# Sparse attention and mixture of experts in one kernel: batch 0's k-th score is found from PSUM with a fused selection, its fallback check is made from the count, and GpSimd's weight subtractions change places

### Which function is being tuned?

```python
sim   = (ctx @ Wq.T).heads . (ctx @ Wk.T).heads / (sqrt(16) * 4)     # 256 x 256 per batch
thr   = top_k(sim, 76).values[:, -1:]                               # the 76th largest of each row
A     = sigmoid(sim) * (sim >= thr)
A     = (A + A.T) / 2
x1    = x + (1 - g) * LN(x) + g * A                                  # g = sigmoid(gamma_raw)
z     = LN(x1)
s     = softmax(z @ gate.T); weights, idx = top_k(s, 2)              # 8 experts, 2 of them weigh
y     = sum_e comb[e] * (silu(z @ w1[e].T) * (z @ w3[e].T)) @ w2[e].T
sh    = (silu(z @ ws1.T) * (z @ ws3.T)) @ ws2.T                      # the shared expert
out   = x1 + y + sh
```

### Which lines change?

In batch 0 the scores stay in PSUM, one bank per tile, and are read there by statistics, Tanh, counting, dropping and masking; the first copy of q is ScalarE's and that of k VectorE's, ahead of gamma's Tanh. In all batches the number of rows whose rank lies in the window is formed from the count, ahead of the rounds, and the k-th value is selected by one fused instruction per tile that compares, multiplies and sums. The fallback leaves its last eight maxima where that selection reads them. The lists of the engines are reordered: batch 0's branch stands between its first two rounds with norm1(1) ahead of it; on GpSimd, lower_up(2), lower_up(3) and lower_down(1) stand behind norm2(0), and lower_up0 comes over from VectorE; ScalarE and TensorE take copies, parts and projections in another order.

```diff
@@ -154,8 +155,12 @@
         ps_y = pb("ps_y")
         ps_qk = [ps_h[0], ps_h[1], ps_u[0], ps_a]
-        ps_sim = [ps_b, ps_y, ps_h[0], ps_h[1]]
-
+        ps_first = [ps_c, ps_y]
+        ps_sim = [None, ps_b, ps_h[0], ps_h[1]]
+
+
+        def hits_at(b):
+            return (ps_a if b == 0 else ps_c)[0:1, 0:1]
         ctx0_in = sem("ctx0_in")
         ctx_in = sem("ctx_in")
...
@@ -275,6 +284,12 @@
                 nc.gpsimd.tensor_tensor(dn_lo[:, a:z_], dn_raw[:, a:z_], dn_hi[:, a:z_].bitcast(F32),
                                         ALU.subtract).then_inc(dn_lo_ready, 1)
+            def lower_up0():
+
+                pool.wait_ge(w_hi, 1)
+                nc.gpsimd.tensor_tensor(up_lo[:, 0], up_raw[:, 0], up_hi[:, 0].bitcast(F32),
+                                        ALU.subtract).then_inc(up_lo0_ready, 1)
+
             def norm1(b):
                 pool.wait_ge(stats1_ready, b + 1)
...
@@ -367,19 +382,20 @@
             deviation0()
             norm1(0)
             sigmoid(0)
+            lower_up0()
             lower_up(1)
-            lower_up(2)
-            lower_up(3)
-            lower_down(1)
             norm2(0)
             first_pivot(1)
+            lower_up(2)
+            second_pivot(1)
             sigmoid(1)
+            lower_up(3)
+            first_pivot(2)
+            lower_down(1)
+            exps(0)
+            lower_up(4)
             sigmoid(2)
-            second_pivot(1)
-            first_pivot(2)
-            lower_up(4)
             first_pivot(3)
-            exps(0)
             norm1(1)
             second_pivot(2)
             low_g(0, 0)
...
@@ -430,6 +446,16 @@
                 nc.scalar.activation(up_hi[:, a:z_], up_raw[:, a:z_], ACT.Copy).then_inc(w_hi, 1)
                 nc.scalar.activation(dn_hi[:, a:z_], dn_raw[:, a:z_], ACT.Copy).then_inc(w_hi, 1)
+            def copy_q0():
+                act.wait_ge(qk_ready, 1)
+                nc.scalar.activation(qkT[0][:, 0, :], ps_qk[0][0:DC, 0:N], ACT.Copy).then_inc(qk_copied, 1)
+
+            def tanh_first():
+                for t in range(T):
+                    act.wait_ge(first_stats, t + 1)
+                    last = nc.scalar.activation(sig[0][:, t, :], ps_first[t][:, 0:N], ACT.Tanh, scale=SIM_SCALE / 2)
+                last.then_inc(tanh_ready, 1)
+
             def copy_qk(b):
                 act.wait_ge(qk_ready, b + 1)
                 for a in range(2):
...
@@ -439,7 +465,7 @@
             def copy_scores(b):
                 v = ps_sim[b][:, :].rearrange("p (t n) -> p t n", t=T)
                 for t in range(T):
-                    act.wait_ge(sim_ready, b + 1)
+                    act.wait_ge(sim_ready, b)
                     nc.scalar.activation(scores[b][:, t, :], v[:, t, :], ACT.Copy).then_inc(sim_copied, 1)
                 nc.scalar.activation(sig[b][:, :, :], v, ACT.Tanh, scale=SIM_SCALE / 2).then_inc(tanh_ready, 1)
...
@@ -509,21 +535,21 @@
+            copy_q0()
+            tanh_first()
             tanh_gamma()
-            copy_qk(0)
-            copy_scores(0)
+            copy_qk(1)
+            copy_qk(2)
+            upper_parts(0)
+            copy_qk(3)
+            copy_scores(1)
+            upper_parts(1)
             upper_gate()
-            upper_parts(0)
-            copy_qk(1)
-            upper_parts(1)
-            copy_qk(2)
-            copy_scores(1)
+            copy_scores(2)
+            upper_parts(2)
+            copy_scores(3)
             round_pick()
-            upper_parts(2)
-            copy_scores(2)
             upper_parts(3)
-            copy_qk(3)
-            copy_scores(3)
             high_z(0)
             balance_scores(1)
             upper_parts(4)
...
@@ -592,10 +618,24 @@
                 dve.wait_ge(x_in[b], 16)
                 stats(x_sb[:, b], st1[b], mv1[b], stats1_ready)
+            def copy_k0():
+                dve.wait_ge(qk_ready, 1)
+                nc.vector.tensor_copy(qkT[0][:, 1, :], ps_qk[0][DC:2 * DC, 0:N]).then_inc(k0_copied, 1)
+
+            def first_score_stats():
+
+                for t in range(T):
+                    dve.wait_ge(first_sim, t + 1)
+                    nc.vector.bn_stats(st0[0][:, t, :], ps_first[t][:, 0:N]).then_inc(first_stats, 1)
+                dve.wait_ge(first_stats, T)
+                for t in range(T):
+                    last = nc.vector.bn_aggr(mv0[0][:, t, :], st0[0][:, t, :])
+                last.then_inc(stats0_ready, 1)
+
             def score_stats(b):
                 for t in range(T):
-                    dve.wait_ge(sim_copied, T * b + t + 1)
+                    dve.wait_ge(sim_copied, T * (b - 1) + t + 1)
                     last = nc.vector.bn_stats(st0[b][:, t, :], scores[b][:, t, :])
                 link(last)
                 for t in range(T):
...
@@ -607,23 +647,40 @@
                 dve.wait_ge(pivot0_ready, 1)
                 link(nc.vector.scalar_tensor_tensor(pivot[0][:, :], dev[0][:, :], FIRST_PIVOT, mv0[0][:, :, 0],
                                                     ALU.mult, ALU.add))
-                for t in range(T):
-                    last = nc.vector.tensor_scalar(over[:, t, :], scores[0][:, t, :], pivot[0][:, t:t + 1], 0.0,
+                dve.wait_ge(tanh_ready, 1)
+                for t in range(T):
+                    last = nc.vector.tensor_scalar(over[:, t, :], ps_first[t][:, 0:N], pivot[0][:, t:t + 1], 0.0,
                                                    ALU.is_gt, ALU.add, accum_out=count[:, t:t + 1])
                 link(last)
                 link(nc.vector.scalar_tensor_tensor(first_delta[:, :], count[:, :], float(AIM), step[0][:, :],
                                                     ALU.subtract, ALU.mult))
                 nc.vector.tensor_tensor(pivot[0][:, :], pivot[0][:, :], first_delta[:, :], ALU.add).then_inc(pivot_ready, 1)
+            def scores_of(b, t):
+                return ps_first[t][:, 0:N] if b == 0 else scores[b][:, t, :]
+
             def drop_above(b):
                 dve.wait_ge(pivot_ready, b + 1)
                 for t in range(T):
-                    last = nc.vector.tensor_scalar(over[:, t, :], scores[b][:, t, :], pivot[b][:, t:t + 1], 0.0,
-                                                   ALU.is_gt, ALU.add, accum_out=count[:, t:t + 1])
-                link(last)
-                link(nc.vector.scalar_tensor_tensor(left[:, :, :], over[:, :, :], LOWEST, scores[b][:, :, :],
-                                                    ALU.mult, ALU.add))
+                    nc.vector.tensor_scalar(over[:, t, :], scores_of(b, t), pivot[b][:, t:t + 1], 0.0,
+                                            ALU.is_gt, ALU.add, accum_out=count[:, t:t + 1]).then_inc(count_ready, 1)
+                dve.wait_ge(count_ready, T * (b + 1))
+                nc.vector.tensor_scalar(not_over[:, :], count[:, :], float(TOPK - 1), None, ALU.is_le)                    .then_inc(dve_self, 1)
+                done[0] += 1
+                mid_mark = done[0]
+                for t in range(T):
+                    nc.vector.scalar_tensor_tensor(left[:, t, :], over[:, t, :], LOWEST, scores_of(b, t),
+                                                   ALU.mult, ALU.add).then_inc(dve_self, 1)
+                    done[0] += 1
+                    near_mark[t] = done[0]
+                    if t == 0:
+                        dve.wait_ge(dve_self, mid_mark)
+                        if b >= 1:
+                            dve.wait_ge(hits_ready, b)
+                        nc.vector.scalar_tensor_tensor(in_window[:, :], count[:, :], float(TOPK - WINDOW),
+                                                       not_over[:, :], ALU.is_ge, ALU.mult,
+                                                       accum_out=hit[:, :]).then_inc(hit_ready, 1)
             def take_near(b, r):
...
@@ -635,58 +692,61 @@
                         done[0] += 1
                         near_mark[t] = done[0]
                 for t in range(T):
-                    if r > 0:
-                        dve.wait_ge(dve_self, near_mark[t])
+                    dve.wait_ge(dve_self, near_mark[t])
                     nc.vector.max(near[:, t, 8 * r:8 * r + 8], left[:, t, :]).then_inc(dve_self, 1)
                     done[0] += 1
                     near_mark[t] = done[0]
             def pick_kth(b):
-                dve.wait_ge(dve_self, near_mark[T - 1])
-                dve.wait_ge(above_ready, 1)
-                link(nc.vector.tensor_tensor(place[:, :, :], above[:, :, :],
-                                             count[:, :].unsqueeze(2).broadcast_to([P, T, WINDOW]), ALU.is_equal))
-                if b >= 1:
-                    dve.wait_ge(hits_ready, b)
-                nc.vector.tensor_reduce(hit[:, :], place[:, :, :], axis=mybir.AxisListType.XY, op=ALU.add)\
-                    .then_inc(hit_ready, 1)
-                last = nc.vector.tensor_tensor(kth_pick[:, :, :], near[:, :, :], place[:, :, :], ALU.mult)
+                if b == 0:
```

(100 more changed lines are left out.)

### What did one profiled run look like?

One profiled execution on the slowest core, in us unless ns is written; L12 is line 12 of the kernel. 1 busy time (PEld: TensorE's weight loads), 2 busy tenths in 40 slices (PEclk: granted clock), 3 DMA queues, 4 the chain that ended last, 5 costly groups with the idle time before them and its releaser, 6 DMA issues.

```text
span 133.2 us, 2475 instructions
## 1 busy us (share of the span) xinstructions
PE 120.8 (91%) x858; PEld 108.0 (81%) x858; DVE 93.7 (70%) x292; ACT 45.9 (34%) x99; POOL 83.8 (63%) x117
## 2 busy tenths in 40 slices
PE   5999999274979969999999999999999999999990
PEld 5676679164979849799999989999998999999990
DVE  0068999589899958899968999795887544153522
ACT  3139795017534134143103432410343313233210
POOL 7506999329899899589788848782374256232500
PEclk9999999999999999999999999999999999999999
DMA  2899940000000000000002000000200000020002
GB/s 66 216 341 304 381 161 0 2 5 0 2 0 0 0 7 2 0 0 0 5 2 79 0 0 5 2 0 0 79 5 0 0 7 0 0 79 0 0 5 79
DMA packets 5902, 6.11 MB, mean 46 GB/s; under 512 B 704, under 2 KB 5312, under 8 KB 5888
## 3 DMA queue, kind: packets, MB, share of 16 engines
q1 hardware_dynamic: 5520, 5.90, 13.7%
q10 hardware_dynamic: 368, 0.04, 0.2%
HBM read 4.89 MB, written 1.05 MB: 45 GB/s over the span
## 4 chain that ended last, share of the span: by engine, by line
PE 61%; DVE 23%; POOL 4%; issue 4%; DMA 4%; DVEq 1%; ACT 1%; ACTq 0%
PE ps_y L1054 18%; PE ps_h L1029 16%; PE ps_u L1029 15%; PE ps_c L1044 5%; DMA gamma_sb<-in_gamma 4%; DVE near L640 3%; DVE left L633 2%; DVE place L648 2%; DVE lgx L741 2%; DVE kth_pick L654 2%; PE ps_b L941 2%; DVE over L622 1%; PE ps_a L959 1%; DVE left L625 1%; PE ps_b L971 1%
## 5 line engine op out<-in xcount | busy, mean ns | idle before, releaser
L343 POOL TENSOR_TENSOR g_lo<-gc,g_hi 128x512 fp32r<-128x512 f32 (+1 forms) x19 | 22.2, 1173 | 20.2 <-ACT g_hi L490 20.2
L479 ACT ACTIVATE sil<-ps_h 128x512 f32<-128x512 f32 (+1 forms) x20 | 11.0, 551 | 35.4 <-PE ps_h L1029 35.4
L1054 PE MATMUL ps_y<-dn_hi,g_hi 128*128 128x256 f32 x72 | 21.4, 297 | 0.6 <-POOL g_lo L343 0.6
L1054 PE MATMUL ps_y<-dn_lo,g_hi 128*128 128x256 f32 x72 | 20.1, 279 | 0.0
L1054 PE MATMUL ps_y<-dn_hi,g_lo 128*128 128x256 f32 x72 | 20.0, 278 | 0.0
L490 ACT ACTIVATE g_hi<-gc 128x512 fp32r<-128x512 f32 (+1 forms) x19 | 11.0, 583 | 19.0 <-DVE gc L797 16.2
L928 PEld LDWEIGHTS ps_u<-ident 128*128 128x128 f32 x82 | 13.9, 258 | 4.2 <-issue 2.6
L928 PE MATMUL ps_u<-ident 128*128 128x128 f32 x82 | 15.8, 357 | 1.6 <-POOL ident L350 1.6
L797 DVE TENSOR_TENSOR gc<-prod,ps_c 128x512 f32<-128x512 f32 x15 | 10.2, 680 | 9.5 <-PE ps_c L1044 9.5
L1029 PE MATMUL ps_h<-z_hi,up_hi 128*128 128x256 f32 x72 | 15.1, 291 | 1.0 <-DVE gc L782 1.0
L1054 PEld LDWEIGHTS ps_y<-dn_hi,g_hi 128*128 128x128 f32 x72 | 13.5, 188 | 2.0 <-issue 0.8
(11 more groups left out here) (139 smaller groups left out, 254.7 us busy)
## 6 DMA issues: line engine op xcount, KB each, us to landing
x_sb<-in_x SPq DMA_DIRECT2D x4, 256.0 KB, 5.9
up_raw<-in_w1t SPq DMA_DIRECT2D x4, 256.0 KB, 5.9
up_raw<-in_w3t SPq DMA_DIRECT2D x4, 256.0 KB, 6.0
dn_raw<-in_w2t SPq DMA_DIRECT2D x4, 256.0 KB, 6.4
out_x<-fin SPq DMA_DIRECT2D x4, 256.0 KB, 2.1
ctx_sb<-in_ctxT SPq DMA_DIRECT2D x1, 192.0 KB, 4.6
up_raw<-in_ws1t SPq DMA_DIRECT2D x1, 128.0 KB, 4.2
up_raw<-in_ws3t SPq DMA_DIRECT2D x1, 128.0 KB, 4.1
```

The costliest lines, as they stand in the source:

```text
L343: nc.gpsimd.tensor_tensor(g_lo[i % 3][:, :w], gc[i % 2][:, :w], g_hi[i % 3][:, :w].bitcast(F32), ALU.subtract).then_inc(glo_ready, 1)
L479: nc.scalar.activation(sil[i % 2][:, :w], ps_h[i % 2][:, :w], ACT.Silu).then_inc(silu_ready, 1)
L1054: last = nc.tensor.matmul(ps_y[:, t * D:(t + 1) * D], g[i % 3][:, tok], w[:, e, :], start=(s == 0 and t == 0 and m == 0), stop=(s == SLOTS ...
```

### How fast was the old version?

| | |
|---|---|
| time, median of 3 (lowest to highest) | 136.52 us (135.07 to 137.39) |
| the profiled execution's own time, its span | 135.0 us, 133.2 us |
| busy over the span: TensorE, VectorE, ScalarE, GpSimd | 120.8, 93.7, 45.9, 83.8 us |
| granted TensorE clock | 1.00 throughout |
| TensorE busy in 24-30, 30-36, 36-42, 42-48, 48-54, 54-60 us | 3.36, 4.32, 4.97, 5.05, 5.64, 5.85 of 6 us |
| GpSimd busy in the same stretches | 1.48, 5.28, 5.77, 5.29, 5.67, 3.81 of 6 us |
| TensorE busy in 60-130 us | 69.92 of 70 us |

### What did the forecast say?

The end was taken to follow batch 1's normalised rows, timed by GpSimd: 5.9 us added work less 3.3 gained makes rs 2.6 later, VectorE absorbs 0.3; 136.5 + 2.3 = 138.8 us, 8 in 10 between 135.8 and 141.0.

### Did it help?

The kernel now needs 3.1% more time.

| | before | after |
|---|---|---|
| time, median of 10 (lowest to highest) | 136.53 us (135.07 to 137.39) | 140.61 us (139.05 to 141.07) |
| ratio to before, 95% interval | | 1.0306 [1.0249, 1.0362] |
| profiled execution: its time, its span | 135.0, 133.2 us | 139.13, 137.3 us |
| busy: TensorE, VectorE, ScalarE, GpSimd | 120.8, 93.7, 45.9, 83.8 us | 124.7, 91.2, 45.2, 83.9 us |
| granted TensorE clock, mean of the span | 1.00 | 0.963 |

A forecast was written before the change was run, and what follows sets the result against it.

The forecast's parts named there:

- What bounds the kernel: Past 56 us TensorE is busy almost without a gap, so the end moves with the arrival of batch 1's normalised rows.
- Batch 0's gain of 3.3 us: Batch 0's chain: earlier threshold search and faster selection, less the count's wait and norm1(1), bring masks and norm2(0) 3.3 us earlier.
- 5.9 us more work in GpSimd's full stretch: GpSimd, batch 0's second variance to batch 1's rs: two weight subtractions of 2.33 us and one of 1.25 enter.
- from rs to the end: Batch 1's rs comes 2.6 us later, VectorE's work ahead of z absorbs some 0.3, so the end comes 2.3 us later.
- The strongest way to the other side: TensorE at its faster pace, count not waiting, batch 0 gaining 5 us, GpSimd recovering another 1.5 us: 135.8 us.
- the selection's 4 us: Batch 0's fused selection, with GpSimd idle meanwhile, should take 0.5 us instead of 4.8.

### Why was the prediction right in its mechanism and short in its size?

The main cause of the slowdown: three weight subtractions of GpSimd were moved from a stretch in which it idled into one in which it had no idle time, and that stretch ends with what TensorE waits for. With the kernel before and GpSimd's new order alone the time was 143.33 us, 5% over before. With the changed kernel and only the three subtractions put back ahead of batch 0's second norm it was 137.28 us (before beside it 136.24), so that about 3 of the 4.1 us are gone; with five unread products at the head left out as well it was 136.93 us, a ratio of 1.0041 [0.998, 1.0102], no measurable difference, but the shorter head alone brings batch 0's scores 0.8 us forward.

The forecast was 138.8 us, in a range from 135.8 to 141.0; the measured 140.61 us is 1.8 us above the one and just inside the other. In what follows, rs is batch 1's inverse deviation, which GpSimd makes; z is batch 1's normalised rows, which VectorE makes of it for TensorE; g_lo is the lo part of an expert's gated values, which GpSimd makes for TensorE's down products.

- **What bounds the kernel: right.** The forecast was that the end follows the moment at which z reaches TensorE. z came 3.98 us later and the span grew by 4.1 us.
- **Batch 0's gain of 3.3 us: half a microsecond too large.** The masks came 3.6 us earlier (21.65 instead of 25.27 us). The count waited 1.77 us for TensorE (1.7 forecast), and the fused selection took 0.4 us (0.5 forecast). But the second norm came only 2.8 us earlier: TensorE was held by 18 unread products until 23.6 us, so VectorE waited 0.92 us for the transposed masks.
- **5.9 us more work in GpSimd's full stretch: right, but the stretch grew by only 5.4,** from 24.9 to 30.3 us. rs ended 2.55 us later, and 2.6 was forecast: that this met so closely is luck in part, as both terms were too large by about half a microsecond.
- **The step that failed: from rs to the end.** The forecast had z wait for rs, took 2.6 us there, let VectorE absorb 0.3, and left TensorE's pace as it was: 2.3 us. Measured were 3.98. z did not wait for rs: it started 2.0 us after rs was done (0.57 us before the change), right behind a product of VectorE that waits for TensorE. With the subtractions put back and the shorter head, rs was done 1.1 us earlier than before the change and z still started 1.5 us later than then. GpSimd's delay reached z through TensorE, whose first product that needs g_lo came 2.80 us later, and then took 1.18 us more to reach z, because TensorE had waited 1.8 us for GpSimd (and, with only two short products between, 0.5 us for ScalarE just ahead of that), and then ran at a granted clock of 0.67 and 0.76 in 51 to 54 and 54 to 57 us: batch 0's last up products ahead of z took 3.74 us where they had taken 2.83. With unread products in the waits the clock was 1.00, z came after 5.93 instead of 7.45 us, and the time was 138.13 us, a ratio of 1.0188 instead of 1.0306. z then started 2.06 us later than before the change, close to the forecast's 2.3: what the forecast lacked was the price of the lower clock. The section "Part 1: The HAM clock gate" of the Trainium skill's page "TensorE: Matmul & The Clock Gate" says that the array's clock depends on how busy TensorE has lately been; these traces agree, with 0.50 behind the wait and 1.00 where the wait was filled.
- **The strongest way to the other side (the count doesn't wait, 135.8 us)** was not met by the changed kernel in any of its timed executions, of which the fastest took 139.05 us. The pace that it needs exists: with the subtractions put back, traced executions of 133.5 us showed the first score products at 0.68 instead of 1.15 us. With the changed order of GpSimd and unread products in two of TensorE's waits, one execution of four took 134.04 us; it was not traced, so whether it started at that pace is open.
- **That the selection's 4 us were worth having: only with the early count.** In the kernel before with GpSimd's new order, and so with GpSimd quiet there, the two instructions of the selection fell from 2.2 and 2.1 to 0.2 us each, and the masks came at 25.09 instead of 25.27 us, because the sum of the hits stood on TensorE behind unread products: VectorE waited 4.04 us for it. The slow instructions had hidden another wait of nearly their length.

### What carries over to other kernels?

Before work is moved off a moment where it disturbs another engine, look where it lands: the busy share of that engine in the new place, and who waits for its last instruction there. An engine with no gap in 25 us hands nearly all of the added time on to whoever waits at the end (here 5.4 of 5.9 us). And price a longer wait of TensorE twice: once as the wait, once for the products behind it, which may run at the lower clock; here that was 1.2 us with the change and 3.2 us with the subtractions put back and the shorter head, enough to undo a lead of 1.7 us.

### What was unexpected of the hardware?

- In the changed kernel the granted clock fell from 1.00 to 0.50 at 52 us, 1 us after TensorE had taken up work again behind a wait of 1.8 us (the first passes of the up products then took 0.21 us each instead of 0.12). At 38 to 39 us it fell inside a wait of 3.0 us. There the trace shows no loss: GpSimd had no wait between 26 and 56 us, and TensorE waited for it again at 49 to 51 us.
- At the start the profile says 1.00 while the products run at little more than half the later pace: a pair of score products took 1.15 us in one kernel's trace and 0.68 in another's with the same list of TensorE. One kernel's times spread from 133.52 to 138.34 us; what decides the pace of an execution is left open.
- Some of VectorE's smallest instructions took many times as long beside GpSimd's subtractions. With the change, the check of 128x2 counts took 2.17 us (0.30 in batch 0); it started 0.24 us after a subtraction of GpSimd had started and ended with it at 35.1 us. The section "SBUF: two separate sides" of the Trainium skill's page "SBUF — State Buffer" says that GpSimd shares a pair of ports with those instructions of VectorE that use both of its ports or read two operands from SBUF, and that whichever starts first holds the pair for its whole instruction; this row agrees. Products of 128x512 that read one operand from PSUM took 0.68 us on average before and after.
